# A decoder layer's instruction orders, DMA order and PSUM homes are replaced

### Which function is being tuned?

```python
x = _layernorm(x + attn(x, W_q, W_kv, W_o))         # 16 heads of 16: q and kv, FFT over the head's
                                                    # 16 channels, both scaled to norm 1, kv summed
                                                    # causally over tokens, product, inverse FFT, W_o
x = _layernorm(x + xattn(x, ctx, ctx))              # 16 heads, causal softmax attention on the context
x = _layernorm(x + ffn(x, weight, rram_variation))
# ffn: x_q = +-0.5 or 0 by |x| > 0.33;  w_q = +-0.6 or 0 by |weight| > 0.2
#      x_q @ (w_q + rram_variation).T
```

### What does the change do?

The four compute engines' lists and the sync engine's list are replaced by new ones with nearly the same steps. The PSUM tables are new. Residuals and attention outputs, some of which lay in PSUM for late blocks, all go to SBUF. The inputs are loaded in another order, and most loads and transposing transfers have a wait of their own for their buffer. The first layer norm's last step of six blocks (0, 3, 6, 7, 9, 15) is on VectorE, against four (0, 3, 12, 15); the other blocks have it on ScalarE, with a `shift_of` on VectorE ahead of it. The weights of the feed-forward are made in the same seven VectorE steps, at other places. The remaining functions are as they were, but for the names of tables and the constants on GpSimd, which are set by single calls.

```diff
-IN_PSUM = ((0, 0, 0, 0, 0, 0, 0, 0, 0, 0, 0, 0, 0, 0, 0, 0),
-           (0, 0, 0, 0, 0, 0, 0, 0, 0, 0, 0, 0, 0, 1, 1, 1),
-           (0, 0, 0, 0, 0, 0, 0, 0, 0, 0, 1, 0, 1, 0, 1, 1))
+FOLD_KV, FOLD_Q, FOLD_OUT = (0, 1), (0, 2), 5
-PROJ = (6, 1, 3, 0, 6, 5, 1, 6, 0, 4, 1, 2, 1, 2, 1, 3)
+PROJ = (1, 2, 0, 4, 3, 1, 2, 5, 1, 7, 6, 0, 4, 5, 7, 5)
...
         def residual(n, i):
-            if IN_PSUM[i][n]:
-                return pv(n)[:, :, 0:HD] if i == 1 else heads(p[(ATT, None, FFN)[i][n]][:, 0:DIM])
-            return heads((r1, r2, r3)[i][n % len((r1, r2, r3)[i])][:])
+            return heads((r1, r2, r3)[i][n % RING][:])
...
             sp.dma_start(first_s[:], kv_dft).then_inc(in_first, 16)
             load_xT(0)
             sp.dma_start(wq_s[1][:], w_q[1]).then_inc(in_q[1], 16)
+            load_keys(2)
+            load_vals(2)
             load_xT(1)
+            load_keys(4)
+            sp.dma_start(pairs_s[:], pairs).then_inc(in_pairs, 16)
+            load_x(4)
+            load_keys(5)
             load_xT(2)
-            sp.dma_start(idftT_s[:], idftT).then_inc(in_out, 16)
-            sp.dma_start(pairs_s[:], pairs).then_inc(in_pairs, 16)
+            sp.dma_start(fw_s[:], ffn_wT).then_inc(in_fw, 16)
+            load_xT(4)
+            load_vals(3)
+            sp.dma_start(ident_s[:], ident).then_inc(in_ident, 16)
             load_xT(3)
-            load_xT(4)
-            sp.dma_start(ident_s[:], ident).then_inc(in_ident, 16)
+            sp.dma_start(woT_s[:], w_oT).then_inc(in_wo, 16)
             sp.dma_start(upto_s[:], upto).then_inc(in_upto, 16)
-            sp.dma_start(fv_s[:], ffn_vT).then_inc(in_ffn, 16)
+            sp.dma_start(fv_s[:], ffn_vT).then_inc(in_fv, 16)
             load_x(0)
             load_x(1)
-            sp.dma_start(woT_s[:], w_oT).then_inc(in_out, 16)
-            load_xT(5)
-            sp.dma_start(fw_s[:], ffn_wT).then_inc(in_ffn, 16)
-            load_keys(0)
...
+            load_vals(4)
+            load_x(2)
             sp.wait_ge(proj, 3)
             load_xT(8)
+            sp.dma_start(idftT_s[:], idftT).then_inc(in_idft, 16)
+            load_vals(1)
+            load_xT(5)
...
             pe.wait_ge(y_done, 1)
             transpose_y(0)
+            pe.wait_ge(in_idft, 16)
+            pe.wait_ge(in_wo, 16)
+            fold_out()
             pe.wait_ge(normed, 2)
+            cumulate(2)
+            pe.wait_ge(normed, 3)
             cumulate(1)
-            pe.wait_ge(normed, 3)
-            cumulate(2)
-            pe.wait_ge(yT_copied, 1)
+            pe.wait_ge(w_out_ready, 1)
             attend(0)
...
             dve.wait_ge(squared, 1)
             sum_squares(0)
+            dve.wait_ge(in_fw, 16)
+            ffn_high()
+            dve.wait_ge(ffn_seq, 1)
+            ffn_sign()
+            dve.wait_ge(squared, 2)
+            sum_squares(1)
             dve.wait_ge(rsA_squared, 1)
             half_step(0)
-            dve.wait_ge(squared, 2)
-            sum_squares(1)
             dve.wait_ge(half_done, 1)
             refine_norms(0)
             dve.wait_ge(rnA_done, 1)
             unit_vectors(0)
             dve.wait_ge(squared, 3)
             sum_squares(2)
+            dve.wait_ge(in_fv, 16)
+            ffn_sum()
             dve.wait_ge(rsA_squared, 2)
             half_step(1)
```

More of the change, by code:

```diff
@@ L157, in decoder_layer @@
[L157 to L164, removed]
@@ L190, in decoder_layer @@
[L190 to L193, removed]
+        in_first, in_kv, in_idft, in_wo, in_upto, in_ident = (
+            sem(n) for n in ("in_first", "in_kv", "in_idft", "in_wo", "in_upto", "in_ident"))
+        in_pairs, in_fw, in_fv, warm_ready, power_set, x1_clear = (
+            sem(n) for n in ("in_pairs", "in_fw", "in_fv", "warm_ready", "power_set", "x1_clear"))
@@ new lines, in decoder_layer @@
+        ident_ready, x1_b_clear, folded_out, w_out_ready, ffn_seq, proj = (
+            sem(n) for n in ("ident_ready", "x1_b_clear", "folded_out", "w_out_ready", "ffn_seq", "proj"))
+        squared, ssq_done, lnA_done, rsA_done, rsA_squared, half_done = (
+            sem(n) for n in ("squared", "ssq_done", "lnA_done", "rsA_done", "rsA_squared", "half_done"))
+        rnA_done, normed, cum, straight, crossed, y_cos = (
+            sem(n) for n in ("rnA_done", "normed", "cum", "straight", "crossed", "y_cos"))
@@ new lines, in decoder_layer @@
+        y_done, yT, yT_copied, attended, x1_done, x1_done_act = (
+            sem(n) for n in ("y_done", "yT", "yT_copied", "attended", "x1_done", "x1_done_act"))
+        x1_b_done, approx, x1T_done, x1T_copied, scored, outT_copied = (
+            sem(n) for n in ("x1_b_done", "approx", "x1T_done", "x1T_copied", "scored", "outT_copied"))
+        outT_copied_dve, out_done, rden_done, att_done, x2_done, above_done = (
+            sem(n) for n in ("outT_copied_dve", "out_done", "rden_done", "att_done", "x2_done", "above_done"))
@@ new lines, in decoder_layer @@
+        above_done_pool, xq_done, xqT, xqT_copied, ffn, out_ready = (
+            sem(n) for n in ("above_done_pool", "xq_done", "xqT", "xqT_copied", "ffn", "out_ready"))
+        out_ready_dve, mask_go = (
+            sem(n) for n in ("out_ready_dve", "mask_go"))
+        in_q, x1T_b_in, xqT_in, stored, folded_kv, folded_q = (
+            [sem(f"{n}{i}") for i in range(2)] for n in ("in_q", "x1T_b_in", "xqT_in", "stored", "folded_kv", "folded_q"))
+        w_kv_ready, w_q_ready = (
+            [sem(f"{n}{i}") for i in range(2)] for n in ("w_kv_ready", "w_q_ready"))
@@ L195, in decoder_layer @@
+        added, neg_done, var, ve_done, rstd_done, shift_done = (
+            [sem(f"{n}{i}") for i in range(3)] for n in ("added", "neg_done", "var", "ve_done", "rstd_done", "shift_done"))
+        maxed, exps, masked, pv_done = (
+            [sem(f"{n}{i}") for i in range(4)] for n in ("maxed", "exps", "masked", "pv_done"))
+        xT_in, x_in, keys_in, vals_in = (
+            [sem(f"{n}{i}") for i in range(6)] for n in ("xT_in", "x_in", "keys_in", "vals_in"))
         block = stack.enter_context(nc.Block())
@@ L248, in _ @@
[L248 to L252, removed]
+            sp.dma_start(idftT_s[:], idftT).then_inc(in_idft, 16)
+            load_vals(1)
+            load_xT(5)
+            sp.wait_ge(proj, 4)
+            load_xT(10)
+            load_x(5)
+            load_keys(1)
+            load_vals(0)
+            load_vals(5)
+            load_xT(6)
+            load_keys(0)
+            load_keys(3)
+            load_xT(7)
@@ L253, in _ @@
+            load_x(3)
+            sp.wait_ge(proj, 5)
+            load_xT(9)
+            sp.wait_ge(added[0], 1)
+            load_x(6)
+            sp.wait_ge(proj, 6)
+            load_xT(11)
+            sp.wait_ge(proj, 7)
+            load_xT(12)
             sp.wait_ge(x1_b_done, 1)
             transpose_x1_b(0)
-            load_xT(9)
-            load_keys(4)
+            sp.wait_ge(proj, 8)
+            load_xT(13)
+            sp.wait_ge(added[0], 2)
+            load_x(7)
+            sp.wait_ge(added[0], 3)
@@ L272, in _ @@
+            load_keys(6)
+            sp.wait_ge(added[0], 5)
+            load_x(10)
+            sp.wait_ge(proj, 10)
+            load_xT(15)
             sp.wait_ge(x1_b_done, 4)
+            sp.wait_ge(approx, 2)
             transpose_x1_b(3)
-            load_keys(6)
-            load_xT(15)
-            sp.wait_ge(x1_b_done, 5)
+            sp.wait_ge(pv_done[2], 1)
+            load_vals(6)
+            sp.wait_ge(added[0], 6)
+            load_x(11)
+            sp.wait_ge(scored, 2)
@@ L277, in _ @@
+            load_keys(7)
+            sp.wait_ge(added[0], 7)
+            load_x(12)
             sp.wait_ge(approx, 3)
             transpose_x1_b(4)
+            sp.wait_ge(pv_done[1], 2)
+            load_vals(7)
+            sp.wait_ge(approx, 4)
+            sp.wait_ge(x1_b_done, 6)
+            transpose_x1_b(5)
+            sp.wait_ge(scored, 3)
+            load_keys(8)
             sp.wait_ge(xq_done, 1)
             transpose_xq(0)
-            load_vals(5)
-            load_x(8)
-            sp.wait_ge(x1_b_done, 6)
@@ L302, in _ @@
+            transpose_x1_b(7)
+            sp.wait_ge(scored, 5)
+            load_keys(10)
+            sp.wait_ge(added[0], 10)
+            load_x(15)
+            transpose_xq(2)
             sp.wait_ge(out_ready, 2)
             store(1)
-            transpose_x1_b(7)
-            load_keys(9)
-            load_x(15)
-            load_vals(6)
+            sp.wait_ge(pv_done[3], 5)
+            load_vals(10)
+            sp.wait_ge(x1_b_done, 9)
+            transpose_x1_b(8)
+            sp.wait_ge(scored, 6)
@@ L424, in ternary_above @@
                 nc.gpsimd.tensor_scalar(above[n % RING][:], x2[n % RING][:], TH_X, None, ALU.is_gt).then_inc(above_done_pool, 1)
-            clear_x1()
+            clear_x1(3)
+            clear_x1(0)
+            clear_x1(2)
+            clear_x1(5)
+            clear_x1(4)
```

(246 more changed lines are left out.)

2041 lines of the change are left out of this document (918 added, 1123 removed).

### Where does the old version spend its time?

How to read it: one execution, slowest core, us unless ns; L and a number is a source line. 1 busy time by engine, 2 the same in 40 slices (tenths; PEclk the granted TensorE clock), 3 DMA queues, 4 the chain that set the end, 5 groups by cost and what they waited for, 6 DMA issues and landing times.

```text
span 150.8 us, 4766 instructions
## 1 busy us (share of the span) xinstructions
PE 134.4 (89%) x1737; PEld 91.3 (61%) x1737; DVE 132.4 (88%) x421; ACT 115.8 (77%) x319; POOL 100.6 (67%) x212
## 2 busy tenths in 40 slices
PE   6999999999997999999999989998998988996440
PEld 1955747465763547775685756775676766664230
DVE  0228999999988899998999999999999999999972
ACT  3245656767894587979998999979999899978940
POOL 4020262518854657758889789799989899998542
PEclk9999999999999999999999999999999999999997
DMA  4889944150279305542283137856576962102222
GB/s 145 242 266 325 286 166 110 38 137 2 56 204 208 99 0 152 151 137 58 58 238 91 35 63 152 261 127 179 120 236 108 125 172 57 35 4 70 76 71 70
DMA packets 24713, 19.33 MB, mean 128 GB/s; under 512 B 13169, under 2 KB 20209, under 8 KB 24689
## 3 DMA queue, kind: packets, MB, share of 16 engines
q1 hardware_dynamic: 24400, 18.76, 47.3%
q10 hardware_dynamic: 288, 0.26, 0.5%
HBM read 14.16 MB, written 2.10 MB: 108 GB/s over the span
## 4 chain that ended last, share of the span: by engine, by line
PE 50%; DVE 18%; POOL 13%; ACT 9%; issue 6%; DMA 2%; POOLq 0%
PE banks L839 11%; DVE x L2131 7%; PE banks L886 6%; PE banks L859 6%; PE banks L893 6%; POOL probs L419 5%; ACT probs L1486 4%; PE banks L845 4%; PE banks L913 4%; POOL rstd L413 4%; PE banks L876 3%; PE banks L900 3%; POOL ve L408 2%; PE banks L869 2%; PE banks L800 2%
## 5 line engine op out<-in xcount | busy, mean ns | idle before, releaser
L419 POOL TENSOR_SCALAR_AFFINE_SELECT probs<-probs 128x512 f32<-128x512 f32 x64 | 41.1, 661 | 8.0 <-ACT probs L1486 7.4
L2131 DVE TENSOR_REDUCE x<-banks 128x4 f32<-128x512 f32 x64 | 41.7, 679 | 2.2 <-PE banks L869 2.1
L1486 ACT ACTIVATE probs<-banks 128x512 f32<-128x512 f32 x64 | 34.9, 602 | 3.9 <-PE banks L886 3.6
L413 POOL TENSOR_TENSOR rstd<-ve,power 128x1 f32<-128x1 f32 x48 | 27.8, 583 | 2.8
L839 PE MATMUL banks<-w_in,xT_s 128*128 128x512 f32 x60 | 28.4, 601 | 0.0
L1504 ACT ACTIVATE dev<-r,neg 128x256 f32<-128x256 f32 x41 | 21.0, 515 | 2.4 <-DVE neg L2104 2.4
L893 PE MATMUL banks<-probs,vals 128*32 128x128 f32 x512 | 19.5, 278 | 0.7 <-ACT probs L1486 0.3
L886 PE MATMUL banks<-x1T,keys 32*128 32x128 f32 x512 | 18.8, 283 | 1.1 <-ACT yT_s L1474 0.4
L886 PEld LDWEIGHTS banks<-x1T,keys 32*128 32x128 f32 x512 | 15.7, 186 | 5.8 <-DVE x L2131 2.3
L408 POOL TENSOR_SCALAR ve<-spread 128x1 f32<-128x1 f32 x48 | 10.2, 213 | 13.1 <-ACT dev L1504 9.9
L859 PE MATMUL banks<-w_out,yT_s 128*128 128x256 f32 x64 | 17.1, 389 | 0.0
(11 more groups left out here) (87 smaller groups left out, 254.1 us busy)
## 6 DMA issues: line engine op xcount, KB each, us to landing
keys<-ctxK SPq DMA_DIRECT2D x16, 256.0 KB, 4.1
vals<-ctxV SPq DMA_DIRECT2D x16, 256.0 KB, 3.6
xT_s<-xT SPq DMA_DIRECT2D x16, 128.0 KB, 3.2
x_s<-x SPq DMA_DIRECT2D x16, 128.0 KB, 3.3
out<-res SPq DMA_DIRECT2D x16, 128.0 KB, 2.5
fv_s<-ffn_vT SPq DMA_DIRECT2D x1, 256.0 KB, 3.7
woT_s<-w_oT SPq DMA_DIRECT2D x1, 256.0 KB, 4.1
fw_s<-ffn_wT SPq DMA_DIRECT2D x1, 256.0 KB, 4.8
```

Source lines behind the costliest of these rows:

```text
L413: nc.gpsimd.tensor_tensor(rstd[i][n % RING][:], ve[i][n % RING][:], power[:], ALU.pow).then_inc(rstd_done[i], 1)
L419: nc.gpsimd.affine_select(out=part, in_=part, compare_op=ALU.is_ge, fill=0.0, base=0, pattern=[[0, GH], [1, TOK]], channel_multiplier=-1). ...
L1486: nc.scalar.activation(probs[n % RING][:, c, :, :].rearrange("p g q -> p (g q)"), p[SCORES[n][c]][:], ACT.Exp, scale=HD ** -0.5).then_inc( ...
L2131: nc.vector.tensor_reduce(x1[n % X1R][:, c::GH, HD], p[APPROX[n][c]][:].rearrange("p (h k) -> p h k", h=GH), AX.X, ALU.max, negate=True).t ...
```

### How long did it take before?

| what | value |
|---|---|
| median of 3 timed runs | 152.91 us (152.67 to 154.21) |
| profiled execution, first to last instruction | 150.8 us |
| PE (TensorE matmul) busy | 134.4 us, 89% |
| DVE (VectorE) busy | 132.4 us, 88%, 421 instructions |
| ACT (ScalarE) busy | 115.8 us, 77%, 319 instructions |
| POOL (GpSimd) busy | 100.6 us, 67%, 212 instructions |
| moved by DMA | 19.33 MB |
| chain that ended last | PE 50%, DVE 18%, POOL 13%, ACT 9% |

### What did the forecast say?

The prediction took VectorE to bound the kernel and summed 152.9 + 0.6 (moved normalisations) - 1.2 (weight steps at the start) - 1.0 (idle time in the middle) = 151.3 us, with a range of 147.0 to 156.0 us.

### What happened to the run time?

Run time went up by 1.0%.

| | before | after |
|---|---|---|
| median of 11 runs each | 153.47 us (152.67 to 155.51) | 154.62 us (154.04 to 155.83) |
| ratio, 95% interval | | 1.0104 [1.0066, 1.0141] |
| profiled span | 150.8 us | 152.5 us |

The kernel became slower by 1.0%, where 151.3 us and "faster" were forecast; the time is inside the forecast range, but above the time before. All ratios in this document are of fast runs alone, while the medians hold all runs; the quotient of the two medians here is 1.0075.

A forecast was written before the change was run, and what follows sets the result against it.

The forecast's parts named there:

- three stores of idle time: VectorE's idle time, the only possible gain: 9.7 us at the start, 4.8 us in the middle, 4.2 us at the end.
- 2.2 credited: Gains forecast from VectorE's idle time: 1.2 us for weight steps moved into the start, 1 us from the middle.
- VectorE bounds this kernel: From 15 to 135 us VectorE is busy for 115.22 of 120 us, with DMA engines at half load.
- Three weight steps into the idle start: Feed-forward weight steps of 0.54, 0.68 and 0.68 us move into VectorE's idle start; 1.2 of 1.9 us credited.
- 1 us of idle time in the middle: Of VectorE's 4.8 us idle in the middle, the new order was estimated to win 1 us.
- The tail's order is nearly the old one, so nothing there: VectorE's 4.2 us of idle time at the end: no gain credited.
- The strongest way to slower, late weights: Start: early keys and values delay the second weight to 14.8 us; about 155.5 us; slower by over 1%: 0.28.
- the inverse-transform table: Start, in the slower case: lands at about 18 us, 4.46 MB in, with VectorE and TensorE held up behind it.

### Why was the prediction wrong?

- **The main cause, as far as the runs show it.** The new order makes VectorE's list longer without more work. Of its 421 steps 57 instead of 14 now stand directly behind the step that feeds them, and such a step begins 34 ns after that one's end where most others begin some 80 ns before their neighbour's. From first to last instruction VectorE did 0.7 us less work and waited 2.4 us less, but overlap and gaps of neighbours took 5.0 us (43 more such steps at 115 ns make 4.9): 149.5 us against 147.7, which is the growth of the profiled span (152.5 against 150.8 us; the kernel is 1.0% slower, with medians of 154.62 against 153.47 us). The chain of work that ended last moved from TensorE (50%, VectorE 18%) to VectorE (38%, TensorE 22%). That such a wait costs time by itself was shown in the kernel before, where 43 needless waits on the step just ahead, no step moved, lengthened it by 2.0% [1.28%, 2.69%].
- **How much of the 1.0% it is.** In one run, 40 of these steps read a constant tile instead of what the step ahead made, with all orders kept. Without these dependences the kernel after was 0.58% [0.28%, 0.88%] over the kernel before, instead of 1.04% [0.66%, 1.41%]: about half, and the intervals overlap, so that the share is an estimate. VectorE got 2.8 us of overlap and gaps back and spent 3.0 us more in waits, most of it for TensorE's results. The rest goes with the order in the last third: block 12's attention ends 6.7 us earlier, the row maxima of blocks 8 to 10 end 2 to 3 us later, the last exponential 2.4 us and the last result 1.7 us later. That is read from the two traces; no run put that order, the PSUM tables or ScalarE's order back alone (ScalarE's overlap fell too, from 27.2 to 23.1 us), so which of them sets the end stays open.
- **That a new order can win only from three stores of idle time, with VectorE's work as good as unchanged: the step that failed.** The sum of durations was indeed nearly the same (161.5 and 160.8 us). But how long the engine needs for it isn't fixed: busy time rose from 132.4 to 134.9 us since neighbours overlapped less. The sum had no term for which step stands next to which; it measured 5.0 us. The idle time itself was rated well in sum, though not by place: VectorE's waits fell by 2.4 us against 2.2 credited. That the two agree is luck, as 3.5 us came off in the first 60% of its work and 1.0 us was added in the rest.
- **"VectorE bounds this kernel": too narrow.** TensorE was busy for 113.80 of the same 120 us in the middle, nearly as long as VectorE's 115.22. Time given back to VectorE turned in good part into waits for TensorE's results: without 40 of the dependences, four groups of such waits came to 3.8 us, where three had been 1.3 us.
- **Three weight steps into the idle start, credited with 1.2 us: measured 0.** They moved, from 18.10, 20.18 and 33.83 us to 11.35, 11.81 and 14.66 us, but VectorE was busy for 5.41 of the first 15 us against 5.33: it waited 1.42 us for the first weight, other steps left the start in their place, and the first block's attention came at 21.0 instead of 19.2 us.
- **1 us of idle time in the middle: it came, and was spent.** From 15 to 135 us VectorE's idle time fell from 4.78 to 3.67 us. The idle share was the wrong account, since busy time holds the lost overlap.
- **"The tail's order is nearly the old one, so nothing there": missed.** The last 10% of VectorE's work took 15.8 us against 14.4, and the last exponential came 2.4 us later.
- **The strongest way to slower, late weights: right side, wrong reason.** Keys and values loaded early were to hold up the weights, and so the first attention output by 2 to 3 us. It came 1.8 us later. But with five other transfers moved behind the first weight, and its wait gone, it was still 1.5 us late and the kernel after was at 1.0104 [1.0071, 1.0137] of before, no better. A late start of that size was made up later: at 60% of VectorE's work the new order was 1.9 us ahead. For the inverse-transform table the trace shows no wait of TensorE.
- **Rivals that fell.** With the masks of the last eight blocks cut to a quarter in both kernels, GpSimd idled for 10 to 12 us late in each, and the change still cost about 0.9%. With TensorE's late 0.58 us wait for a transposed input removed, 0.80% [0.36%, 1.25%] were left. And with 22 of the direct steps moved one place down it was 2.77% over before: VectorE waited 3.1 us more, and ScalarE's waits for negative means rose from 5.2 to 7.7 us.

### What carries over to other kernels?

When steps of a full engine are put in a new order, count how many stand directly behind the step that feeds them, and price each from the trace by its start against the neighbour's end; here that was 115 ns start to start, and about 70 ns of the kernel's time each where 43 were added. Don't take "busy" for work: compare the sum of durations, the overlap and the waits apart. Moving the step away from its feeder is no cure by itself, since a later producer delays what other engines wait for. To fill the space between with work that nobody waits for sooner is what follows from this; no run here tried it.

### What did the runs show of the hardware?

- **Overlap of ScalarE's neighbours.** A ScalarE step directly behind its feeder begins 32 ns after that one's end; neighbours that overlap do so by some 110 ns (111 before, 106 after, in the mean). The direct pairs rose from 18 to 31, and ScalarE's overlap fell from 27.2 to 23.1 us; its busy time is 117.8 us after, 115.8 before.
- **VectorE's steps got shorter when GpSimd had less to do.** A group of VectorE in the kernel before, then in the kernel before with light masks:

```profile
L2122 DVE TENSOR_SCALAR above<-x 128x256 bf16<-128x256 f32 x9 | 3.2, 356 | 0.0
```

```profile
L2123 DVE TENSOR_SCALAR above<-x 128x256 bf16<-128x256 f32 x9 | 2.5, 277 | 0.0
```

  The same nine steps took 277 ns each instead of 356, and VectorE's durations sum to 158.4 us instead of 161.5. The Trainium skill, page "SBUF — State Buffer", section "SBUF: two separate sides", says that a GpSimd step and a VectorE step of certain kinds (in a two-port mode, or with two SBUF inputs while GpSimd reads SBUF) take a shared pair of ports, which whoever starts first keeps for the whole instruction. The 79 ns are in keeping with that, though no run here isolates the port.
- **Transfers at the start stand in a queue of issues.** Most leave SyncE's queue 0.47 us apart. The first weight, twelfth in it, was issued at 5.97 us and landed 5.36 us later; late in the kernel one store's issue took 1.60 us, and the transfer behind it, at 100.65 us, was what TensorE then waited for.
